# A gated attention and expert kernel: weights issued earlier, the first gate's scores, row spreads and expert unit 0 at other steps

**Trace summary.** How to read it: one execution, slowest core, us unless ns; L and a number is a source line. 1 busy time by engine, 2 the same in 40 slices (tenths; PEclk the granted TensorE clock), 3 DMA queues, 4 the chain that set the end, 5 groups by cost and what they waited for, 6 DMA issues and landing times.

```text
span 184.8 us, 3229 instructions
## 1 busy us (share of the span) xinstructions
PE 164.3 (89%) x1050; PEld 104.6 (57%) x1050; DVE 128.5 (70%) x336; ACT 94.2 (51%) x186; POOL 86.3 (47%) x89
## 2 busy tenths in 40 slices
PE   7657998898898959999999999999999999678973
PEld 2212545444465525535788767778888878355632
DVE  6674489888885892226668798866697767499951
ACT  3235257777776514232456855556646475625230
POOL 8245020499937970223455364646658554132110
PEclk9996999999999555555799999999999999969985
DMA  4967714554430000322133233173434410000011
GB/s 136 297 172 202 200 36 108 150 187 136 129 90 1 4 0 23 98 59 57 60 87 123 78 119 108 34 202 127 126 112 128 133 60 4 0 0 0 0 57 57
DMA packets 12175, 17.08 MB, mean 92 GB/s; under 512 B 1744, under 2 KB 7008, under 8 KB 12160
## 3 DMA queue, kind: packets, MB, share of 16 engines
q1 hardware_dynamic: 12160, 16.89, 31.3%
HBM read 13.09 MB, written 0.59 MB: 74 GB/s over the span
## 4 chain that ended last, share of the span: by engine, by line
PE 57%; DVE 22%; ACT 6%; issue 5%; POOL 3%; DMA 3%; SPq 1%; POOLq 0%; DVEq 0%; ACTq 0%
PE ps L703 8%; PE ps L705 7%; PE ps L704 7%; PE ps L730 4%; DMA x<-x 3%; PE ps L773 3%; POOL stage L433 3%; PE ps L823 3%; PE ps L826 3%; PE ps L824 3%; DVE ps L1047 2%; PE ps L682 2%; PE ps L651 2%; DVE xn L956 2%; DVE negm L1111 2%
## 5 line engine op out<-in xcount | busy, mean ns | idle before, releaser
L433 POOL TENSOR_TENSOR stage<-stage,web_sb 128x512 f32<-128x512 f32 x32 | 41.3, 1292 | 45.1 <-ACT stage L513 32.3
L1039 DVE TENSOR_TENSOR hl<-ps,hh 128x512 fp32r<-128x512 f32 x32 | 22.1, 691 | 19.5 <-ACT hh L502 19.2
L513 ACT ACTIVATE stage<-ps,bcol 128x512 f32<-128x512 f32 x32 | 22.0, 688 | 19.0 <-PE ps L705 17.4
L703 PE MATMUL ps<-xh,wh 128*128 128x512 f32 x64 | 29.4, 459 | 0.5 <-DVE hl L1039 0.4
L502 ACT ACTIVATE hh<-ps 128x512 fp32r<-128x512 f32 x32 | 19.1, 597 | 17.2 <-DVE ps L1047 16.9
L705 PE MATMUL ps<-xh,wl 128*128 128x512 f32 x64 | 27.1, 424 | 0.0
L704 PE MATMUL ps<-xl,wh 128*128 128x512 f32 x64 | 27.0, 422 | 0.0
L1111 DVE TENSOR_REDUCE negm<-ps 128x4 f32<-128x512 f32 x32 | 21.5, 683 | 7.8 <-PE ps L730 7.2
L1047 DVE SCALAR_TENSOR_TENSOR ps<-ps,bcol,stage 128x512 f32<-128x512 f32 x32 | 24.1, 754 | 2.7 <-POOL stage L433 2.6
L535 ACT ACTIVATE pe<-ps 128x512 f32<-128x512 f32 x32 | 19.0, 596 | 7.2 <-PE ps L757 5.7
L378 POOL TENSOR_TENSOR rstd<-var_eps,minus_half 128x4 f32<-128x4 f32 (+1 forms) x10 | 8.9, 891 | 23.1 <-DVE var_eps L951 23.1
(11 more groups left out here) (135 smaller groups left out, 264.9 us busy)
## 6 DMA issues: line engine op xcount, KB each, us to landing
web_sb<-web_dram SPq DMA_DIRECT2D x30, 256.0 KB, 3.3
w_raw<-w_big SPq DMA_DIRECT2D x4, 576.0 KB, 3.9
ks<-parts SPq DMA_DIRECT2D x12, 128.0 KB, 2.4
qs<-parts SPq DMA_DIRECT2D x12, 128.0 KB, 2.4
w_raw<-w_big SPq DMA_DIRECT2D x2, 384.0 KB, 4.4
wb<-w_b SPq DMA_DIRECT2D x1, 528.0 KB, 6.7
x<-x SPq DMA_DIRECT2D x2, 256.0 KB, 4.4
ctx_sb<-ctx_t SPq DMA_DIRECT2D x2, 256.0 KB, 5.3
```

Of the source, the lines that this page charges most:

```text
L433: pool.tensor_tensor(sw[:, u % SRING, :], sw[:, u % SRING, :], web[:, u % WEB, :], ALU.mult).then_inc(sw_done, 1)
L513: act.activation(sw[:, u % SRING, :], ps[:, a_bank(u), :], ACT.Silu, bias=bcol[:, u % E, 0:1]).then_inc(s_done, 1)
L703: pe_.matmul(ps[:, bank, :], wh[:, e, cols], xh[:, half(h)], start=True, stop=False)
L1039: dve.tensor_tensor(hl[:, u % HRING, :], ps[:, c_bank(u), :], hh[:, u % HRING, :].bitcast(F32), ALU.subtract).then_inc(lo_done, 1)
```

**Old kernel.**

| quantity | value |
|---|---|
| median of 3 runs | 185.11 us (184.99 to 186.15) |
| profiled execution | 186.62 us, span 184.8 us |
| TensorE busy | 164.3 us, 89% of the span |
| VectorE busy | 128.5 us, 70% |
| ScalarE busy | 94.2 us, 51% |
| GpSimd busy | 86.3 us, 47% |
| chain that ended last | TensorE 57%, VectorE 22%, ScalarE 6% |
| expert up matmuls, chain share | 22% (three lines, 7 to 8% each) |
| expert weight loads in flight, us from issue to landing | 3.9 (576 KB), 4.4 (384 KB) |
| spread rows from DRAM, us from issue to landing | 3.3 |

**Task.**

```python
x = x + tanh(g_xattn[0]) * L0_xattn(layernorm(x), ctx, ...)   # 16 heads of width 8, softmax
x = x + tanh(g_ffn[0])   * L0_ffn(layernorm(x), ...)          # 16 experts, 4 chosen for each token
x = x + tanh(g_xattn[1]) * L1_xattn(layernorm(x), ctx, ...)   # one head
x = x + tanh(g_ffn[1])   * L1_ffn(layernorm(x), ...)          # three products, tanh

def L0_ffn(x, ...):
    s = sigmoid(x @ Wg.T)                 # 16 scores; groups of 4
    # the 2 groups with the largest maxima, in them the 4 largest scores
    w = chosen s / sum(chosen s) * 2.5
    for e in range(16):
        h = silu(x @ W1[e].T + b1[e]) * (x @ W3[e].T + b3[e])
        y = y + (h @ W2[e].T + b2[e]) * w[:, e]
```

**Patch.** The weight chunks are issued one place earlier in the queue, the first ahead of the last rows of half 1's queries. GpSimd makes all 16 splits before the first gate's root, and the bias for the second attention's values moves into the expert loop. The first gate's scores come after the step's attention products, and wait for the fp32 transpose alone, which is now copied before the rounded one. Unit 0's two banks run at steps 38 and 39; unit 1 at 46 and 47. The rows of experts 0 and 1 are spread from the weights' columns, against the identity, with no turn and copy ahead of them; the turn follows them. The b2 product of half 0 comes at unit 8. In the gate ScalarE adds the one of the sigmoid, and the scale of 2.5 is folded into the last multiplication.

```diff
-STEP_EXP = 43
+STEP_EXP = 38
+STEP_SILU = 41
+STEP_ROWS = 44
         def wts_bank(h):
-            return (0, 6)[h]
+            return (3, 6)[h]
 # sync queue
+            load_weights(0)
             place_rows(3, 0)
             place_maxima(0)
+            load_weights(1)
             for part in (1, 2):
                 place_rows(3, part)
             place_maxima(1)
-            load_weights(0)
+            load_weights(2)
...
                 place_maxima(b)
-                if b <= len(CHUNKS):
-                    load_weights(b - 1)
+                if b + 1 < len(CHUNKS):
+                    load_weights(b + 1)
 # GpSimd
             for e in range(E):
                 split_w(e)
-                if e == 1:
+                if e == 4:
                     add_bias(0, 1)
-                if e == SPLITS_FIRST - 1:
-                    root(2, 0)
-                    pool.wait_ge(xn_ready, norm_count(2, 0))
-            for h in range(HALVES):
-                add_bias(1, h)
+            root(2, 0)
...
+                if u in (E + 1, E + 3):
+                    add_bias(1, (u - E) // 2)
 # ScalarE
+                act.activation(xn_t[:, columns], src, ACT.Copy).then_inc(xn_t_ready, 1)
                 if norm == 2:
-                    act.activation(xh[:, columns], src, ACT.Copy)
-                act.activation(xn_t[:, columns], src, ACT.Copy).then_inc(xn_t_ready, 1)
+                    act.activation(xh[:, columns], src, ACT.Copy).then_inc(xh_ready, 1)
...
+                act.wait_ge(gate_exp, 2 * h + 1)
+                act.activation(sg[:, seqs(h), :], sg[:, seqs(h), :], ACT.Identity,
+                               bias=v_cols[:, 0, HD:VC]).then_inc(gate_exp, 1)
...
-                if step == STEP_EXP:
+                if step == STEP_SILU:
                     act.activation(warm[:, :], minus_half[:, 0:1], ACT.Silu)
-                if step == STEP_EXP + 1:
+                if step == STEP_SILU + 2:
                     act.wait_ge(bcol_in, 16)
                     silu(0)
-                    row_out(0)
+                if step in (STEP_ROWS, STEP_ROWS + 1):
+                    row_out(step - STEP_ROWS)
             silu(1)
-            row_out(1)
 # TensorE
             def gate_scores(h):
                 pe_.wait_ge(xn_t_ready, norm_count(2, h))
-                pe_.wait_ge(low_done, h + 1)
                 if h == 0:
                     pe_.wait_ge(wf_evac, 2)
+                else:
+                    pe_.wait_ge(low_done, 2)
...
             def spread_row(e):
-                pe_.wait_ge(wt_evac, 1)
+                pe_.wait_ge(wts_ready, 1)
                 pe_.wait_ge(turned_evac, B - 1 + e)
-                pe_.matmul(ps[:, 4 + e, :], ident[0:E, e:e + 1].broadcast_to([E, P]), wt_t[:, half(0)],
-                           start=True, stop=True).then_inc(web_mm, 1)
+                for i in range(HB):
+                    m = pe_.matmul(ps[:, 4 + e, tok(i)], wts[:, i, e:e + 1].broadcast_to([P, P]), ident, start=True,
+                                   stop=True)
+                m.then_inc(web_mm, 1)
 # TensorE's steps: scores and turn of the weights leave the head of the step
-                if step == STEP_N2 + 5:
-                    gate_scores(0)
-                if step == STEP_N2 + 10:
-                    turn_weights(0)
 # TensorE, at the step's end
+                if step == STEP_N2 + 5:
+                    gate_scores(0)
                 if step == STEP_EXP:
                     pe_.wait_ge(low_done, 1)
-                    pe_.wait_ge(wt_evac, 1)
-                    pe_.wait_ge(exp_done, NG)
                     up(0, slice(0, 1))
                 if step == STEP_EXP + 1:
+                    pe_.wait_ge(gate_evac, 1)
+                    up(0, slice(1, 2))
+                if step == STEP_ROWS:
                     spread_row(0)
-                if step == STEP_EXP + 3:
-                    up(0, slice(1, 2))
-                if step == STEP_EXP + 4:
+                if step == STEP_ROWS + 1:
+                    spread_row(1)
+                    pe_.wait_ge(exp_done, NG)
+                    turn_weights(0)
+                if step == STEP_ROWS + 2:
                     up(1, slice(0, 1))
-                    spread_row(1)
+                if step == STEP_ROWS + 3:
                     up(1, slice(1, 2))
...
-            open_sum(0)
...
+                if u == 8:
+                    open_sum(0)
-                if u == 13:
+                if u == 12:
                     turn_weights(1)
-                if u == 15:
+                if u == 14:
                     pe_.wait_ge(web_evac, BY_PE)
                     open_sum(1)
 # VectorE
             def sigmoids(h):
                 sig = sg[:, seqs(h)]
-                dve.wait_ge(gate_exp, h + 1)
-                link(dve.tensor_scalar(sig, sig, 1.0, None, ALU.add))
+                dve.wait_ge(gate_exp, 2 * h + 2)
                 link(dve.reciprocal(sig, sig))
...
-                link(dve.tensor_scalar(total, total, ROUTE_SCALE, None, ALU.mult))
-                dve.tensor_tensor(w, w, total.unsqueeze(2).broadcast_to([P, HB, E]), ALU.mult).then_inc(wts_ready, 1)
+                dve.scalar_tensor_tensor(w, w, ROUTE_SCALE, total.unsqueeze(2).broadcast_to([P, HB, E]), ALU.mult,
+                                         ALU.mult).then_inc(wts_ready, 1)
...
-                if step == STEP_N2 + 10:
+                if step == STEP_N2 + 14:
                     weights_out(0)
```

More of the change, by code:

```diff
@@ L68 @@
 CHUNKS = ((0, 2), (2, 5), (5, 8), (8, 11), (11, 14), (14, 16))
-SPLITS_FIRST = 10
 STARTED = 2
 STEP_N2 = 32
-STEP_EXP = 43
+STEP_EXP = 38
+STEP_SILU = 41
+STEP_ROWS = 44
 HRING = 4
@@ L203, in flamingo @@
         wt_out = sem("wt_out")
+        xh_ready = sem("xh_ready")
         web_mm, web_evac = sem("web_mm"), sem("web_evac")
@@ L822, in down @@
                 pe_.wait_ge(hi_done, u + 1)
-                pe_.matmul(y, wh[:, e, cols], hh[:, w, :], start=False, stop=False, skip_group_check=True)
+                pe_.matmul(y, wh[:, e, cols], hh[:, w, :], start=u == 0, stop=False, skip_group_check=True)
                 pe_.matmul(y, wl[:, e, cols], hh[:, w, :], start=False, stop=False, skip_group_check=True)
@@ L831, in open_sum @@
                 pe_.wait_ge(wt_evac, h + 1)
-                pe_.matmul(ps[:, 4 + h, :], b2_sb[:, :], wt_t[:, half(h)], start=True, stop=True).then_inc(b2_mm, 1)
+                pe_.matmul(ps[:, 4 + h, :], b2_sb[:, :], wt_t[:, half(h)], start=h == 1, stop=True,
+                           skip_group_check=True).then_inc(b2_mm, 1)
             def y_back(k):
@@ L881, in _ @@
             pe_.wait_ge(web_evac, 1)
-            open_sum(0)
             for u in range(STARTED, 2 * E):
+                if u == STARTED:
+                    pe_.wait_ge(wt_evac, 1)
                 if u == E:
@@ L964, in norm_low @@
             def norm_low(h):
-                dve.wait_ge(xn_t_ready, norm_count(2, h))
+                dve.wait_ge(xh_ready, h + 1)
                 dve.tensor_tensor(xl[:, half(h)], ps[:, norm_bank(2, h), :], xh[:, half(h)].bitcast(F32),
@@ L977, in compare_groups @@
                 r, g = raw[:, seqs(h), :], gmax[:, seqs(h), :]
-                dve.memset(cand[:, seqs(h), 0:4], BIG)
                 dve.wait_ge(gate_evac, h + 1)
@@ L1070, in _ @@
             link(dve.memset(v_one[:, :], 0.0))
+            link(dve.memset(cand[:, :, 0:4], BIG))
             dve.memset(v_cols[:, :, HD:VC], 1.0).then_inc(v_pad, 1)
@@ L1207, in _ @@
                     sigmoids(1)
-                if u == 10:
                     share(1)
-                if u == 12:
+                if u == 11:
                     weights_out(1)
```

**After the run.** Faster: a run takes 5.8% less time than it did.

| | before | after |
|---|---|---|
| median, us | 185.05 (184.84 to 186.15, 4 runs) | 174.32 (173.47 to 175.86, 4 runs) |
| ratio | | 0.9418, 95% interval 0.9343 to 0.9494 |
| profiled execution, us | 186.62, span 184.8 | 174.34, span 172.5 |
| TensorE busy, us | 164.3 | 152.6 |
| VectorE busy, us | 128.5 | 123.9 |

The kernel before has two levels of time: its four runs of this table took 184.84 us and more, as did five of the 14 beside the experiments (185.35 to 186.37 us), the other nine took 180.81 to 182.98 us (median 181.14), and the experiments' ratios are taken against these shorter ones, against which 174.44 us has the ratio 0.963. So the change is worth 10.7 us in this table, and 6.8 us against the shorter executions.

What follows compares the result with a forecast made beforehand. TensorE, at its lower clock, was taken to set the pace. Savings of 8.8, 2.6 and 2.8 us, less 1.0 and 1.5, made 11.7 off; 1 given back left 174.5 us, range 171.0 to 180.5.

Steps and rivals of the forecast that it cites:

- the reason given for the clock: At the first gate's scores: a 0.91 us operand wait drops the clock; without it the clock stays up, chance 0.6.
- 8.8: From the turn of the weights to unit 2: 15.8 us pass, shrinking to about 7 at full clock, 8.8 saved.
- 2.6: Gate and scores, before the turn of the weights: shorter gate arithmetic and moved scores together give 2.6 us.
- 2.8 from the clock: From 85 to 90.5 us: running at the full clock gives 2.8 us.
- 1.5 for a late row: At unit 2: the later store of the weights makes its row late, TensorE waits, costing about 1.5 us.
- 1.0 for the b2 product: At unit 8: the b2 product moved there costs 1.0 us.
- 180.6: Case that the clock falls all the same: about 4.5 us go, and the kernel takes 180.6 us.
- the microsecond set aside for the earlier weights in the queue: In the queue: weight chunks in front of half 1's rows, for which 1 us was given back.

**Why the prediction was right.**

The forecast was 174.5 us and 174.32 us was measured. The direction and the mechanism of the gate were right; the reason given for the clock was wrong; and that the sum came within 0.2 us is luck, since its terms missed in ways that cancelled. Below, "the stage" runs from the first gate's first score matmul to ScalarE's first copy of y; in the traced executions it shrank from 70.3 to 58.7 us. Up to unit 2's first matmul 13.0 us were won, where 11.4 were expected (8.8 and 2.6); behind it 1.4 were lost again, where 0.3 were to be won (2.8 from the clock, less 1.5 for a late row and 1.0 for the b2 product).

**The main cause.** The first gate's arithmetic on VectorE leaves TensorE short of work, and in the kernel before TensorE also ran at 0.50 from about 60 to 90.5 us. The change makes that hole shorter and fills it, and the clock stays at 1.00 there. Shorter, because GpSimd's weight splits no longer run beside the gate: putting the weight loads and splits back into the changed kernel made its gate 8.3 us long instead of 5.2, its stage 5.5 us longer and the kernel 3.3 us slower (177.62 against 174.32 us); moving them alone in the kernel before made its gate 5.6 us long instead of 8.8 and its stage 5.8 us shorter (178.77 us). Filled, because unit 0's six matmuls now run in it: putting them back made the stage 3.6 us longer and the kernel 2.9 us slower (177.25 us; up to 1.2 us of that may lie between the two sets of runs). Each of the two, put back, also let the clock fall to 0.50 for 6.8 us of the stage. So both prices hold a share of the clock, and that they may be added is not shown.

**The clock.** The prediction took it as the largest effect: 6.1 of its 10.6 us hang on it (180.6 against 174.5 us). With nothing moved and only TensorE's waits filled by dummy matmuls the kernel before ran at 1.00 throughout the stage and took 179.81 us, 5.2 us less than the 185.05 us; as 1.4 us of the dummies stand in its own chain of waits, the low clock may cost up to 6.6 us there. The other 5.5 us lie between two kernels that both run at the full clock in this stage. But the kernel before has also executions of about 181 us, nine of 14 beside the experiments, and against these the same filler is worth 0.8%, some 1.4 us, and the whole change 6.8 us. Their mean granted clock over the span is 0.925 to 0.946, against 0.883 to 0.895 in the longer ones: 19 to 27 us at 0.50 instead of 39 to 43 (twice the missing share of the span). So most of what the clock gave back in the measured 10.7 us is time at 0.50 that the shorter executions don't have. Where in the span they lose it is not shown, since only an execution of 186.62 us was traced. Where the clock fell for 6.8 us, with the weight splits or unit 0's matmuls put back, the kernel took 177.6 and 177.3 us, not 180.6.

**The step that failed** is the reason for the clock: "after a 0.91 us wait for the first gate's operand the granted clock falls", and scores without the wait would keep it up. With the scores and their 0.91 us wait put back, the changed kernel kept its clock at 1.00 and took 174.44 us. With the scores moved alone, the kernel before lost its clock all the same, at 65.4 instead of 59.8 us, at the end of a hole of 3.82 us, and took 182.84 us. With GpSimd's weight splits alone moved in the kernel before, the wait of 0.91 us was there too, and the clock fell only at 66 us. So the wait alone doesn't bring the clock down, and taking it away doesn't keep it up; what kept it up in these runs was work in the gate's hole behind the scores. What brought it down at 59.8 us in the traced execution of before, ahead of that hole, is open. Since the change also dealt with the hole, the conclusion held though its reason did not.

**The gate.** 2.6 us were expected from the shorter gate and the moved scores together; from the scores' start to the ready weights it went from 10.0 to 6.2 us, 3.8 us. The direction was right and the size too small, since not one but several operations had been slowed: the comparison 1.05 to 0.23 us, the scalar operation on the ranks 0.76 to 0.19, while the reduction between them took 0.23 us in both. From the chain of before:

```profile
63.16 0.23 DVE rank L994
63.41 0.76 DVE rank L1000
```

With GpSimd's weight splits alone moved in the kernel before, and both small operations still in it, the gate was down to 5.6 us from 8.8; taking them out as well left 5.2. The Trainium skill describes such a pattern ("SBUF — State Buffer", section "Who interferes with whom"): operations with two SBUF inputs contend with GpSimd's reads, `tensor_scalar` does in its two-port modes, and `tensor_reduce` doesn't. The lengths agree for the first and the last; that the scalar operation was in such a mode no run shows, only that it was slowed.

**From the weights to unit 2.** The 15.8 us from the turn of the weights to unit 2 were to come down to 7.0; from the ready weights to unit 2's first matmul 6.6 us are left, with the b2 product out of them and two row spreads in 1.79 instead of 4.00 us.

**What was paid back.** Unit 2's row was expected late, at a cost of 1.5 us. TensorE did wait, 1.83 us, but for half 1's normalised tokens. The row's transfer had ended at 75.15 us, and GpSimd took it up only at 76.81, behind its own wait for the same tokens. The amount was right and the cause was another. The b2 product at unit 8 took 1.12 us, as expected (1.0). Nothing of the microsecond set aside for the earlier weights in the queue shows: the scores start at 58.52 us, and started at 59.09. And of the 2.8 us from the full clock behind unit 2, only 0.5 came up to the turn of half 1's tokens (6.1 against 5.6 us), since the 1.83 us wait lies in it. From that turn to the first copy of y the changed kernel took 2.0 us longer; 1.1 of them are the b2 product, and the cause of the other 0.9 is open.

**What to carry to other kernels.**

Where one engine's small, serial work holds up TensorE, ask first who runs beside it: with GpSimd's work out of the way this gate went from 8.8 to 5.6 us, and two operations taken out brought 0.4 more. Then put matmuls that are ready into the hole. It can pay twice where TensorE would otherwise lose its clock: the six matmuls are 1.4 us of work, and moving them shortened the traced stage by 3.6. To tell these apart, fill the waits with dummy matmuls in the old kernel: what it then gains is the clock's, and what still separates it from the new one is not, but for what the dummies themselves cost (here up to 1.4 us).

**What the runs showed of the hardware that was not expected.**

The granted clock didn't follow the nearest wait. It stayed at 1.00 through a wait of 0.91 us at 58 us and through one of 1.83 us at 75 us, with TensorE busy for 1.17 of 3 us:

```profile
74.00:77.00 3.00, 1.17 (x6) 0.67 (x5) 2.50 (x11) 1.18 (x2) 1.20 (x2) 1.00 0.75 245
```

In both cases matmuls stood close together on either side. In the traced run of before it fell to 0.50 at 60 us behind a wait of only 0.91 us. The kernel before with its weight loads and splits alone moved ahead of the gate has the same wait at the same place, with nearly the same work of TensorE ahead of it (busy for 2.19 and 2.09 us of the three from 56 to 59 us), and kept 1.00 up to 66 us. First the stretch behind the scores in before, then the scores and the same stretch with the splits moved:

```profile
60.00:61.00 1.00, 1.00 (x13) 0.72 (x14) 0.59 (x4) 0.10 (x1) 0.92 (x1) 0.50 0.00 0
```

```profile
58.98 1.04 PE L636 MATMUL ps<-wb,xn_t 128*128 128x16 f32 x8 [0.91 <-ACT xn_t L492]
60.00:61.00 1.00, 1.00 (x21) 0.58 (x24) 0.87 (x6) 0.62 (x2) 0.00 (x0) 1.00 0.00 0
```

So the work of TensorE around the fall doesn't tell these two traces apart, and what does is open. In before the clock came back at 90.5 us, though TensorE is busy without a gap from 74 us on. The matmul lengths bear the records out: a link of 512 columns in the chain takes 0.43 us up to 90 us and 0.23 us behind it. The Trainium skill warns that the clock's records may be unreliable and the throttle seen stuck ("TensorE: Matmul & The Clock Gate", section "Seeing it yourself"); here records and lengths agree. With the weight splits or unit 0's matmuls put back into the changed kernel it was back after 6.8 us, with the scores moved alone in the kernel before after 13.7. Why it took 30.7 us in the traced run of before stays open.
